# Other places for VectorE's block work in an attention and FFN kernel, denominators at a block's tail, another epilogue order

## The diff under test

The scans (sum_k), add_q and multiply_qk of the next block move to other places in the tiles; the denominators, their floor and their reciprocal move to the end of tile r = 3, and their widening is split in two and moves to the next block's first tile. The second turning of k moves to r = 3. state_add stands before the wait for the output projection, the moments of x (ln1) for the next tile stand at a tile's end, mask_half of the next tile stands before x1 in some tiles, and POOL takes ln3's reciprocal root one slot later. y, y_n, the hidden mean and the hidden square sum have two buffers. The epilogue has another order and fewer idle matmuls. The diff, cut to its core:

```diff
@@ POOL, a slot @@
+                    if T0 + t:
+                        inv_std("ln3", T0 + t)
                     if not last:
                         inv_std("ln1", t + 1)
...
-                    inv_std("ln3", T0 + (t + 1))
@@ POOL, the end @@
-            for n in (TILES - 3, TILES - 2):
-                inv_std("fin", n + 1)
-                ffn_inv_std(n + 1)
-                add_residual(n)
-            inv_std("fin", TILES)
-            add_residual(TILES - 1)
+            inv_std("ln3", TILES)
+            n, m = TILES - 2, TILES - 1
+            inv_std("fin", n)
+            ffn_inv_std(n)
+            add_residual(n - 1)
+            ffn_inv_std(m)
+            inv_std("fin", m)
+            inv_std("end", 1)
+            add_residual(n)
+            add_residual(m)
@@ ACT, a slot @@
-                    if down:
+                    if down and not (first and t == 2):
                         gelu_half(0, T0 + t - 2)
                     raw_half(0, T0 + t)
+                    if first and t == 2:
+                        gelu_half(0, T0 + t - 2)
+                    if r == 0 and T0 + t:
+                        widen_den(B0 + t // TB, (t // TB) % BPB, False)
...
                         elif r == 2:
                             v_out(1, bank_g0, blk, b)
+                        elif r == 3:
+                            k_tok_out(1, bank_g0, blk, b)
...
                         elif r == 2:
                             k_tok_out(0, bank_s[3], blk, b)
-                            k_tok_out(1, bank_s[2], blk, b)
                         else:
                             q_parity(blk, b)
-                            widen_den(blk, b)
@@ ACT, the end @@
             uT_hi_out(0, n)
+            gelu_half(0, m)
             uT_hi_out(1, n)
+            gelu_half(1, m)
             square_sum(n)
-            gelu_half(0, m)
-            gelu_half(1, m)
@@ DVE, scale_y and normalise_y @@
-                if n >= TILES - 2:
-                    reached(dve, y_n_ready, n)
...
-                reached(dve, out_ready, n)
-                normalised("fin", y_n[:], y[:], n + 1).then_inc(y_n_ready, 1)
+                reached(dve, out_ready, n - 1)
+                name, count = ("fin", n + 1) if n < TILES - 1 else ("end", 1)
+                normalised(name, y_n[:, n % 2], y[:, n % 2], count).then_inc(y_n_ready, 1)
@@ DVE, a slot @@
-                    if not last:
-                        if r == 0:
-                            dve.wait_ge(x_loaded[BPB + t // TB], 16)
-                        moments("ln1", x_all[:, TPB + t], t + 1)
...
                     mask_half(1, T0 + t)
-                    if front and r == 3:
-                        den_floor(bank_g0, nblk)
+                    if front and r == 2:
+                        sum_k(0, nblk, nb)
+                    elif front and r == 3 and not early:
+                        add_q(nblk, nb)
...
-                    if early and r == 2:
-                        sum_k(0, nblk, nb)
-                    elif front and r == 2:
+                    if front and r == 2:
                         sum_k(1, nblk, nb)
                     elif front and r == 3:
-                        den_invert(nblk)
+                        multiply_qk(nblk, nb)
                     ending = last and t == TPB - 1
                     if down and not ending:
                         scale_y(T0 + t - 2)
-                    reached(dve, wo_done, T0 + (t + 1))
-                    moments("ln2", bank_g1[:, 0:D], T0 + (t + 1))
-                    if down and not ending:
-                        normalise_y(T0 + t - 2)
-                    n = T0 + (t + 1)
                     if t < TPB - 1:
                         reached(dve, kv_done, batch * (TPB - 1) + (t + 1))
                         ...
+                    reached(dve, wo_done, T0 + (t + 1))
+                    moments("ln2", bank_g1[:, 0:D], T0 + (t + 1))
...
                     if turns_ahead(t, last):
                         split_xnT(0, bank_s[2], nblk + 1)
+                    if down and not ending:
+                        normalise_y(T0 + t - 2)
+                    if front and r == 3:
+                        den_floor(bank_s[3], nblk)
+                        den_invert(nblk)
+                    if not last and t < TPB - 1:
+                        ahead_moments(t + 1)
+                    n = T0 + (t + 1)
+                    if early and r == 1:
+                        capped_k(nblk, nb)
+                        capped_q(nblk, nb)
+                    mask_first = n < TILES and (not front or r == 2)
+                    if mask_first:
+                        mask_half(0, n)
                     reached(dve, ln_rstd["ln2"], n)
                     ...
+                    if n < TILES and not mask_first:
+                        mask_half(0, n)
                     reached(dve, x1_ready, n)
                     moments("ln3", x1[:, t % 4], n)
-                    if T0 + t + 1 < TILES:
-                        mask_half(0, T0 + t + 1)
-                    if early and r == 1:
-                        capped_k(nblk, nb)
-                        capped_q(nblk, nb)
-                    elif early and r == 2:
-                        sum_k(1, nblk, nb)
-                        multiply_qk(nblk, nb)
-                    elif front and r == 1:
+                    if front and not early and r == 1:
                         add_k(nblk, nb)
-                        sum_k(0, nblk, nb)
-                    elif front and r == 2:
-                        add_q(nblk, nb)
-                        multiply_qk(nblk, nb)
@@ PE, first scores of a block, the j = 3 bank @@
-                        if j == 3 and g == 1:
-                            reached(pe, k_tok_ready, g * 2 + 2)
+                        if j == 3 and g:
+                            reached(pe, den_read, g + 1)
@@ PE, a slot, after turn_x1 @@
-                    if not (first and t == 0):
-                        ...
+                    if r:
+                        turn_den(b, r, g)
...
                     elif front:
-                        denominators(bank_g0, ng)
+                        turn_k(1, bank_g0, ng, nb)
                     else:
                         keep_clock(4, bank_g0)
+                    if r == 0 and T0 + t:
+                        turn_den(b, r, g)
...
                         else:
-                            reached(pe, den_read, ng + 1)
+                            reached(pe, k_tok_ready, ng * 2 + 2)
@@ PE, a slot's end @@
                         elif r == 2:
                             turn_k(0, bank_s[3], ng, nb)
-                            turn_k(1, bank_s[2], ng, nb)
                     if turns_ahead(t, last):
                         turn_xn(0, bank_s[2], ng + 1, (nb + 1) % BPB)
+                    if front and r == 3:
+                        denominators(bank_s[3], ng)
@@ PE, the end @@
             n, m = TILES - 2, TILES - 1
-            keep_clock(6, bank_g0)
             turn_x1(m)
             turn_u(0, n)
+            hidden_half(0, m + 1)
             turn_u(1, n)
-            keep_clock(2, bank_g0)
-            hidden_half(0, m + 1)
             hidden_half(1, m + 1)
```

More of the change, by code:

```diff
@@ L124, in sandwich_block @@
         hid_sum = sb("hid_sum", [P, 2])
-        hid_neg_mean = sb("hid_neg_mean", [P, 1])
+        hid_neg_mean = sb("hid_neg_mean", [P, 2])
         hid_sq = sb("hid_sq", [P, F])
-        hid_sq_sum = sb("hid_sq_sum", [P, 1])
-        LNS = ("ln1", "ln2", "ln3", "fin")
+        hid_sq_sum = sb("hid_sq_sum", [P, 2])
+        LNS = ("ln1", "ln2", "ln3", "fin", "end")
         stats = {n: sb(n + "_stats", [P, 6]) for n in LNS}
         mv = {n: sb(n + "_mv", [P, 2]) for n in LNS}
-        rstd = {n: sb(n + "_rstd", [P, 1]) for n in ("ln1", "ln2", "fin", "ffn")}
+        rstd = {n: sb(n + "_rstd", [P, 1]) for n in ("ln1", "ln2", "fin", "end", "ffn")}
         x1_rstd = sb("x1_rstd", [P, 4])
@@ L358, in one_batch @@
                         add_residual(T0 + t - 2)
-                    inv_std("ln3", T0 + (t + 1))
+                    if first and t == 1:
+                        pool.wait_ge(tern_ready, 4)
+                        pl.memset(v_pad[:, 1].rearrange("p r h c -> p (r h c)"), 0.0).then_inc(v_pad_clear, 1)
             run_batches(pool, one_batch)
-            for n in (TILES - 3, TILES - 2):
-                inv_std("fin", n + 1)
-                ffn_inv_std(n + 1)
-                add_residual(n)
-            inv_std("fin", TILES)
-            add_residual(TILES - 1)
+            inv_std("ln3", TILES)
[8 more added lines that the diff above has]
+            add_residual(m)
         @block.scalar
@@ L435, in k_tok_out, with widen_den @@
                 copy(k_tok[:, b, 2 * pair:2 * pair + 2].rearrange("p r d -> p (r d)"), bank).then_inc(k_tok_ready, 1)
-            def widen_den(blk, b):
+            def widen_den(blk, b, rest):
                 reached(act, den_inv_ready, blk + 1)
```

(55 more changed lines are left out.)

59 lines of the change are left out of this document (30 added, 29 removed).

## What the kernel has to compute

```python
# x: 16 x 1024 x 256, 16 heads of 16, hidden width 1024, all float32
q, k, v = (heads(ln(x) @ W.T) for W in (Wq, Wk, Wv))
q, k = elu(q) + 1, elu(k) + 1
out = einsum('blhd,blhde->blhe', q, cumsum(einsum('blhd,blhe->blhde', k, v), axis=1))
out = out / clip(einsum('blhd,blhd->blh', q, cumsum(k, axis=1)), 1e-6, None)[..., None]
x = x + ln(out.reshape(B, L, 256) @ Wo.T)

h = gelu(ln(x) @ ternary(W_fc).T)                # erf form of Gelu
h = layernorm(h) * ln_w + ln_b                   # over 1024
x = x + ln(h @ ternary(W_proj).T)
```

## Where the time went without the edit

| | |
|---|---|
| time, median of 3 (lowest, highest) | 295.08 us (294.65, 300.04) |
| the profiled execution: time, span | 292.64 us, 290.3 us |
| spans of the eight cores | 286.4 to 290.3 us |
| granted TensorE clock, mean of a core | 0.941 to 0.955 |
| busy PE, DVE, ACT, POOL | 253.0, 195.5, 151.2, 127.6 us |

### Its profile

How to read it: one execution, slowest core, us unless ns; L and a number is a source line. 1 busy time by engine, 2 the same in 40 slices (tenths; PEclk the granted TensorE clock), 3 DMA queues, 4 the chain that set the end, 5 groups by cost and what they waited for, 6 DMA issues and landing times.

```text
span 290.3 us, 6623 instructions; the slowest of 8 cores (286.4 to 290.3 us)
## 1 busy us (share of the span) xinstructions
PE 253.0 (87%) x1931; PEld 191.2 (66%) x1931; DVE 195.5 (67%) x458; ACT 151.2 (52%) x334; POOL 127.6 (44%) x243
## 2 busy tenths in 40 slices
PE   7589799996979899998989899989698998988990
PEld 2277566754858677776777686858585767766770
DVE  5248847727786775769786765687957666867672
ACT  0458413583447564786339547955383434534550
POOL 4150404028381545365662433273908263654224
PEclk9969859999997999999989999999979979999997
DMA  5993000000000000000000000000000000000001
GB/s 143 277 268 110 1 0 3 0 0 3 0 20 1 20 1 20 1 19 4 2 18 0 20 3 19 2 19 2 19 0 21 0 21 0 21 1 20 2 18 36
DMA packets 6642, 8.28 MB, mean 29 GB/s; under 512 B 592, under 2 KB 5968, under 8 KB 6608
## 3 DMA queue, kind: packets, MB, share of 16 engines
q1 hardware_dynamic: 6320, 7.61, 9.1%
q10 hardware_dynamic: 288, 0.26, 0.3%
HBM read 5.77 MB, written 2.10 MB: 27 GB/s over the span
## 4 chain that ended last, share of the span: by engine, by line
PE 51%; DVE 17%; issue 12%; POOL 7%; ACT 6%; DMA 3%; DVEq 2%; POOLq 0%; SPq 0%; ACTq 0%
PE ps L1000 8%; PE ps L1130 8%; PE ps L1171 6%; PE ps L1287 6%; PE ps L1091 5%; PE ps L1120 3%; DMA k_tok<-w_kqv_t 3%; PE ps L1044 3%; PE ps L1276 3%; PE ps L1312 2%; PE ps L1030 2%; DVE y L813 2%; POOL fin_rstd L298 2%; DVE fin_stats L646 2%; POOL ffn_rstd L312 2%
## 5 line engine op out<-in xcount | busy, mean ns | idle before, releaser
L338 POOL TENSOR_SCALAR_AFFINE_SELECT probs<-raw 128x256 f32<-128x256 f32 x64 | 40.6, 664 | 18.9 <-ACT raw L375 18.9
L1171 PE MATMUL ps<-q_par,kT 32*128 32x256 f32 x256 | 35.2, 422 | 3.8 <-DVE xnT_lo L714 2.0
L312 POOL TENSOR_TENSOR ffn_rstd<-ffn_ve,minus_half 128x1 f32<-128x1 f32 x16 | 11.6, 727 | 57.4 <-DVE ffn_ve L797 57.4
L463 ACT ACTIVATE hid_u<-ps,x_rstd 128x512 f32<-128x512 f32 x30 | 20.6, 687 | 28.9 <-PE ps L1091 28.8
L1130 PE MATMUL ps<-w_projT,uT 128*128 128x256 f32 x240 | 32.2, 286 | 0.0
L1130 PEld LDWEIGHTS ps<-w_projT,uT 128*128 128x128 f32 x240 | 29.5, 189 | 3.1 <-issue 2.9
L1171 PEld LDWEIGHTS ps<-q_par,kT 32*128 32x128 f32 x256 | 18.3, 183 | 19.5 <-issue 18.8
L375 ACT ACTIVATE uT<-ps 128x512 fp32r<-128x512 f32 x30 | 16.7, 601 | 25.3 <-PE ps L1120 25.2
L768 DVE TENSOR_TENSOR probs<-ps,causal 128x256 f32<-128x256 f32 x64 | 24.0, 416 | 7.2 <-PE ps L1171 7.2
L1091 PE MATMUL ps<-w_fcT,x1T_hi 128*128 128x512 f32 x64 | 22.3, 430 | 5.9 <-DVE state_add L921 5.1
L791 DVE TENSOR_TENSOR uT<-ps,uT 128x512 fp32r<-128x512 f32 x30 | 19.6, 688 | 10.8 <-ACT uT L375 10.8
(11 more groups left out here) (154 smaller groups left out, 538.4 us busy)
## 6 DMA issues: line engine op xcount, KB each, us to landing
out<-out_sb SPq DMA_DIRECT2D x16, 128.0 KB, 1.7
x_all<-x SPq DMA_DIRECT2D x3, 512.0 KB, 11.7
hid_u<-w_fc_t SPq DMA_DIRECT2D x1, 1024.0 KB, 11.6
v_pad<-w_proj_t SPq DMA_DIRECT2D x1, 1024.0 KB, 16.8
k_tok<-w_kqv_t SPq DMA_DIRECT2D x1, 768.0 KB, 8.9
ln_w_rows<-ln_w SPq DMA_DIRECT2D x1, 512.0 KB, 10.9
x_all<-x ACTq DMA_DIRECT2D x2, 128.0 KB, 3.2
x_all<-x SPq DMA_DIRECT2D x2, 128.0 KB, 2.7
```

The lines of the kernel that those rows point to most:

```text
L338: pl.affine_select(out=probs[:, j, h], in_=raw[:, i, 2 * h:2 * h + 2], compare_op=ALU.is_ge, fill=0.0, base=0, pattern=[[0, 2], [1, P]], c ...
L1171: op = te.matmul(bank_s[j][:, 2 * h * P:2 * (h + 1) * P], kT[rows, b, h, cols], q_par[rows, h, r].rearrange("p e t -> p (e t)"), start=Tru ...
```

## Measured

The edit saved 9.0% of the run time.

The time fell by more than twice what was forecast. The ratio to the kernel before is 0.9096, with a 95% interval of 0.9049 to 0.9143: the compared runs took 294.65 and 295.08 us before and 267.58, 268.51 and 268.54 us after, so about 26.7 us are gone. (Executions in which the cores of one die ran at a lower clock, 277.86 and 279.26 us of the changed kernel among them, are left out of every comparison here.) The spans of the eight cores are 262.4 to 265.8 us, and the mean granted clock is 0.971 to 0.983, where it was 0.941 to 0.955.

A forecast was written before the change was run, and what follows sets the result against it. PE was taken to set the pace, busy 253.0 of 290.3 us, mostly waiting for DVE otherwise. Loop gain 11.5 less 3.5 gives 8.0 us, epilogue 3.0: 295.1 - 8.0 - 3.0 = 284.1 us, range 277.5 to 291.0.

The forecast's parts named there:

- PE's waits for state_add and for the query-key product: In the loop: the waits of 5.2 us over six tiles and 3.6 us over three should both go.
- 5.2 + 2.7 + 3.6 = 11.5 us: Loop gain: masked key-value product, two thirds of the centred hidden rows' wait, and query-key product, before costs.
- 3.5 us given back: Three blocks prepared in the loop: moved scan, sum, product and denominators delay other work, somewhat under one scan each.
- a cost of the epilogue: Epilogue: without idle matmuls the granted clock may drop, costing some tenths of a us.
- state_add ahead of the projection's wait: DVE's list in the loop: state_add written before the output projection's wait removes PE's 5.2 us over six tiles.
- the rival named in the prediction: PE meets another DVE or ACT result behind each removed wait: 292 us; chance of within 2% 0.20.
- The wait for the hidden rows: Ahead of the hidden rows' mean: a scan up to 1.46 us leaves, cutting 2.7 of 4.1 us over three tiles.
- The epilogue: Chain through ACT and DVE at the end: six idle matmuls go, squares move, last y's overlap; 3.0 us gained.
- The last y: Epilogue: it need not wait for the y before it, which began 3.05 us earlier.
- PE's projection: Epilogue: the last y is bound by its projection once it need not wait for the y before.

## Looking back

### Why the time fell by 27 us and not by 11

The prediction was right in direction (faster, chance 0.76), right that PE's waits for state_add and for the query-key product would go, and wrong in size: 284.1 us forecast, range 277.5 to 291.0, about 268 measured.

**The main cause.** PE in this loop stood and waited for results of the other engines at a few places, and the granted clock fell behind some of them. In the trace of the kernel before, on core 5, four half-clock stretches of 3.4 to 6.8 us begin in tile 2 and in tiles 3, 7 and 11, those that prepare the last quarter of a block (at 68.2, 85.3, 150.1 and 211.5 us), and one more in tile 13 (at 235.4 us): 23.9 us of the loop at 1.2 instead of 2.4 GHz, and 16.2 us in the mean of the eight cores. In the changed kernel there is none between 42 and 258 us on any core. The largest part of the gain is the new place of the next block's preparation on DVE and PE: the running sum of k, the sum and the product for q, the second turning of k and the denominators. With that alone the kernel took 281.15 us against 292.87 us (ratio 0.9635), and the three tiles that carried the denominators lost 11.1 us. In the kernel before DVE did the sum for q (1.21 us) and the product at the turn into tile 11, and behind them the mean and the centring of the hidden rows; PE waited for the product, ran the denominators, and only then turned the hidden rows. Then the clock fell, and the group behind them took 1.12 us:

```profile
207.22 1.23 DVE L697 TENSOR_TENSOR qk_sum<-qT,k_sum 128x1024 f32<-128x1024 f32 x1 [0.17 <-DVE qT L664]
208.59 1.92 PE L1030 MATMUL ps<-headblock,qk_sum 128*128 128x8 f32 x16 [1.28 <-DVE qk_sum L697]
210.37 1.07 PE L1120 MATMUL ps<-ident,hid_u 128*128 128x128 f32 x8
...
211.47 1.12 PE L1276 MATMUL ps<-qT,state 128*128 128x128 f32 x4
```

In the changed kernel the second turning of k stands there, which needs neither the sum nor the product, the clock stays at 1.00, and the same group takes 0.61 us:

```profile
191.00 0.60 PE L1046 MATMUL ps<-ident,kT 128*128 128x128 f32 x4
192.10 0.63 PE L1154 MATMUL ps<-ident,hid_u 128*128 128x128 f32 x4 [0.51 <-DVE hid_u L801]
...
193.38 0.61 PE L1307 MATMUL ps<-qT,state 128*128 128x128 f32 x4
```

**The step that failed: waits were counted at their face value.** The gain in the loop was put at 5.2 + 2.7 + 3.6 = 11.5 us, two of PE's waits and two thirds of a third, less 3.5 us given back. Of this the block's preparation had 2.7 + 3.6 - 3.5 = 2.8 us, and alone it brought 11.7. The clock was not in the sum at all, except as a cost of the epilogue, though the page of before shows it. That it is a cause was tested without moving any of DVE's work: with thirty idle matmuls more in those three tiles PE stayed busy, their clock rose from 0.77, 0.90 and 0.91 to 0.93, 1.00 and 1.00, the loop spent 6.0 us at half clock and not 16.2, and the kernel took 288.56 us against 292.87 us (ratio 0.9858, interval 0.9791 to 0.9925). So 4.3 us come by the clock alone, with the idle matmuls' own time already paid. The new places of the block's preparation took about as much half clock away (5.5 us are left) and brought 11.7 us; how that splits between the clock and the waits themselves was not measured.

A wait does not bring the half clock each time. In the kernel before PE waited 0.9 us for state_add in each of tiles 12 to 15, and on core 5 the clock fell in tile 13 alone; on two of the eight cores it fell in none of them. The Trainium skill tells in "TensorE: Matmul & The Clock Gate", section "HAM oscillation — how this bites in real kernels", of a matmul kernel whose waits for DMA between groups of matmuls throttle PE again, so that the next group starts cold. The trace shows the like with waits for DVE, of 1.5 us at most in this loop on core 5: 1.2 GHz behind some of them in the kernel before, and 2.4 GHz throughout the loop of the changed kernel, where the longest wait is 1.0 us.

**A whole item was missed: POOL's clearing of v_pad.** The prediction did not speak of it, and the description of the change does not name it: the clearing of the second half of v_pad moves from slot 2 to the end of slot 1. In the kernel before ACT waited 4.5 us in slot 2 for POOL to do it, and behind ACT's copy stood the copy of uT and PE's numerator. With the clearing alone put back the changed kernel took 274.34 us instead of 267.6 to 268.5 us: about 6 us, 4.5 of them in tile 2 and 1.1 in tile 3, with PE waiting 4.2 us and a half-clock stretch on every core. Not all of this was lost before: from the kernel before to the changed one tile 2 went from 21.1 to 18.4 us (means), and with the clearing put back it took 23.3 us, since POOL has ln3's root ahead of it there. PE's list of waits in the kernel before showed only 1.2 us of it under that name, so that it looked small there.

**state_add ahead of the projection's wait** was credited with its 5.2 us by itself. By itself it costs: with it alone (and normalise_y further down) the kernel took 297.81 us against 292.87 us (ratio 1.0185). PE then waited 4.7 us for the masks of the next tile, nearly what it had waited for state_add, and the loop spent 29.0 us at half clock and not 16.2. That PE meets the next result directly behind a removed wait was the rival named in the prediction, and it holds for this piece. Together with the masks' new places it pays: on top of the block's preparation the last three tiles went from 12.3 or 12.4 us down to 11.4 us each, and the kernel from 281.15 to 278.35 us, less than the 5.2 us booked, as tile 2 grew by 3.0 us (mean) in that kernel. The prediction did not price the masks' places.

**The wait for the hidden rows** was to shrink by 2.7 us. It did not: 4.1 us over three tiles became 4.4 us over twelve waits. Its long pieces were broken up, and the clock holds.

**The 3.5 us given back** for the new places of the scans and of the product are in part seen where the block's preparation stands alone: the tiles behind those with the denominators grew by about 2 us together. In the changed kernel they did not grow, and no wait of PE for the denominators is in its list.

**The epilogue** was booked with 3.0 us, and with six idle matmuls fewer, where the change takes out eight. From the last oT to the end it went from 24.2 to 22.7 us, and with the epilogue's part alone from 24.2 to 22.8 us (means), so 1.3 to 1.5 us are in it; the time of that kernel, 292.44 us against 292.87 us (ratio 1.0015, interval 0.9971 to 1.0058), does not show them. The last y does begin closer to the one before it, as forecast, 2.2 us and not 3.05 us later. In the changed kernel's chain (start, us, what):

```profile
257.46 0.49 DVE y L829
...
259.02 0.56 POOL ffn_rstd L312
...
259.67 0.50 DVE y L829
```

It is then held not by PE's projection, as the prediction had it, but by the reciprocal root of the hidden variance on POOL.

**The account**, by the ratios to the kernel before, which took 292.87, 292.96 or about 294.9 us beside the different runs: the block's preparation 1.000 to 0.9635; the order of state_add and the masks on top to 0.9518; the rest of the change without the clearing to 0.9372; the clearing to 0.9096. By the mean span of the eight cores, one execution of each kernel, the four steps are 11.3, 2.6, 3.5 and 6.5 us. The third step (moments of ln1 and ln3's root elsewhere, the first slots' order and banks, the epilogue) was not taken apart further; 1.4 us of it are the epilogue. Every ratio's interval is 0.005 to 0.008 wide to either side. The last step, 6.5 us by the spans, about 6 us by the times and 8.1 us by the ratios, is known no better than that, and it is the clearing's worth beside all other parts.

### What to carry to other kernels

A wait of the engine that sets the pace can cost more than its length, by the clock that falls with it. So the granted clock of each stage belongs into the sum beside the waits, on all cores, as one core's half-clock time can be twice another's: a stage under 1.00 is where a moved piece may pay more than its wait. Before a wait is booked as a gain, follow the list to the next semaphore that the freed engine meets: here moving one producer up made the kernel 1.9% slower alone and paid as soon as the next producer was moved with it. And read the long waits of the engines that are not the bottleneck in the start-up slots: the place of one clearing on POOL, for which ACT waited 4.5 us before, decided over some 6 us of the changed kernel.

### What the hardware showed that was not expected

Thirty idle matmuls more on PE, ten in each of the three tiles that carried the denominators, made the kernel 4.3 us faster. An estimate of their own time is 6.5 us, from four in a row that took 0.86 us in the kernel before: added work cost less than nothing.

A wait of the same length can cost differently by its place. In the last four tiles of the kernel before, and then of the one with state_add moved ahead and the masks left in place, PE waited so (us in total, times, longest):

```profile
PE ps L1091 <- DVE state_add L921: 3.5, 4, 0.9
```

```profile
PE ps L1171 <- DVE probs L768: 3.4, 4, 0.9
```

With the first the clock fell once in these tiles (one stretch of 3.4 us), with the second three times (three of 3.4 us), on the core shown of each. Over all eight cores there are six such stretches in the last four tiles with the first and twenty with the second; the whole kernels differ by 1.9%. Why the second place is the worse one for the clock was not tried.
